# Attention's output stored as f16 halves and turned by DMA, in a graph-attention and mixture-of-experts kernel on one core

**Trace summary.** One profiled execution on the slowest core, in us unless ns is written; L12 is line 12 of the kernel. 1 busy time (PEld: TensorE's weight loads), 2 busy tenths in 40 slices (PEclk: granted clock), 3 DMA queues, 4 the chain that ended last, 5 costly groups with the idle time before them and its releaser, 6 DMA issues. The chain is left out here.

```text
span 2377.6 us, 63082 instructions
## 1 busy us (share of the span) xinstructions
PE 2109.2 (89%) x23837; PEld 1718.9 (72%) x23838; DVE 1920.0 (81%) x4444; ACT 1769.1 (74%) x2572; POOL 725.4 (31%) x614
## 2 busy tenths in 40 slices
PE   3959999999999999999999999999999956517993
PEld 2636888888888888888888888888878844416882
DVE  4638999999999999999999999999999938573444
ACT  2447989898998989898998989898998843403441
POOL 3002223232322223232222323222232339105771
PEclk9978999999999999999999999999999979558997
DMA  5772233323333333332333233332332145405666
GB/s 138 177 211 64 77 97 82 99 80 86 97 84 91 83 90 85 96 91 75 99 82 98 79 87 97 84 91 79 95 83 53 29 165 182 121 0 112 152 147 212
DMA packets 190092, 240.82 MB, mean 101 GB/s; under 512 B 78752, under 2 KB 146080, under 8 KB 189600
## 3 DMA queue, kind: packets, MB, share of 16 engines
q1 hardware_dynamic: 177488, 207.87, 32.8%
q0 software_dynamic: 8832, 26.22, 3.7%
q10 hardware_dynamic: 3536, 3.41, 0.4%
HBM read 141.09 MB, written 29.49 MB: 72 GB/s over the span
## 5 line engine op out<-in xcount | busy, mean ns | idle before, releaser
L648 ACT ACTIVATE prob<-scores 128x768 f32<-128x768 f32 (+1 forms) x832 | 726.4, 873 | 41.3 <-PE scores L721 26.1
L719 PE MATMUL scores<-Q,K 128*128 128x256 f16 x2704 | 737.9, 273 | 0.2 <-ACT prob_hl L650 0.2
L720 PE MATMUL scores<-Q,K 128*128 128x256 f16 x2704 | 737.6, 273 | 0.0
L650 ACT ACTIVATE prob_hl<-scores 128x768 f16<-128x768 f32 (+1 forms) x832 | 730.0, 877 | 0.0
L562 DVE TENSOR_TENSOR prob_hl<-prob,prob_hl 128x768 f16<-128x768 f32 (+1 forms) x624 | 651.9, 1045 | 59.9 <-ACT prob_hl L650 59.9
L735 PE MATMUL outp<-V,prob_hl 128*128 128x129 f16 x5408 | 586.8, 222 | 3.8 <-DVE prob_hl L562 2.1
L737 PE MATMUL outp<-V,prob_hl 128*128 128x65 f16 x5408 | 563.9, 194 | 0.0
L549 DVE CUSTOM_DVE_ANT_0 ring<-ring,mask 128x512 f32<-128x512 f32 (+1 forms) x784 | 499.0, 672 | 64.2 <-PE ring L698 58.0
L735 PEld LDWEIGHTS outp<-V,prob_hl 128*128 128x128 f16 x5408 | 487.9, 97 | 39.2 <-POOL prob_hl L516 9.5
L698 PE MATMUL ring<-K,Q 128*128 128x512 f16 (+1 forms) x1456 | 476.9, 370 | 39.2 <-ACTq L665 24.5
L737 PEld LDWEIGHTS outp<-V,prob_hl 128*128 128x128 f16 x5408 | 483.2, 98 | 7.1
(11 more groups left out here) (181 smaller groups left out, 1960.0 us busy)
## 6 DMA issues: line engine op xcount, KB each, us to landing
K<-K SPq DMA_DIRECT2D x104, 416.0 KB, 4.0
stage<-in_adj SPq DMA_DIRECT2D x97, 416.0 KB, 3.3
stage<-in_adj_t SPq DMA_DIRECT2D x97, 416.0 KB, 4.3
stage<-in_we POOLq DMA_DIRECT2D x16, 512.0 KB, 5.1
q_dram<-qk SPq DMA_DIRECT2D x52, 128.0 KB, 2.4
K<-qk SPq DMA_DIRECT2D x52, 128.0 KB, 2.5
Q<-q_dram SPq DMA_DIRECT2D x104, 64.0 KB, 3.3
att_dram<-att SPq DMA_DIRECT2D x52, 128.0 KB, 2.2
```

The costliest lines, as they stand in the source:

```text
L648: a.activation(prob[:, g % 2, 0:cols], scores[:, g % 2, 0:cols], ACT.Exp)
L650: a.activation(prob_hl[:, g % 2, HI, 0:cols], scores[:, g % 2, 0:cols], ACT.Exp).then_inc(probs_done, 1)
L719: pe.matmul(o, K[:, h, t * P:(t + 1) * P], Q[:, parity, h, :], start=True, stop=False)
L720: pe.matmul(o, K2[:, u, t * P:(t + 1) * P], Q2[:, u, :], start=False, stop=False)
```

**Starting point.**

| what | value |
|---|---|
| time, median of 3 runs | 2380.64 us (2380.31 to 2381.4) |
| profiled execution: time, span | 2379.3 us, 2377.6 us |
| PE, DVE, ACT, POOL busy | 89%, 81%, 74%, 31% of the span |
| attention, from 140 to 1924 us: PE busy | 1737.7 of 1784 us |
| first matmul of the projection | 1936.9 us |
| last sum of the projection with x starts | 2028.1 us |
| first matmul of the experts' second layer | 2163.5 us |

**Reference program.**

```
x = x + attention(layernorm(x), adj)      # 8 heads of 64
      # softmax(q k^T / 8 - 1e16 (1 - adj)) v, then the sum over heads of att_h @ Wo_h (512 -> 256)
x = x + moe(layernorm(x))                 # gate: relu(x gw1 + gb1) gw2 + gb2, softmax, best 2 of 8 experts
      # expert: gelu(x we1 + be1) we2 + be2, (256 -> 512 -> 256), weighted and summed
```

**Modification.**

`attend` writes each output as two f16 halves, with four POOL instructions a step in place of two, and two stores a pair of steps in place of one. `mix` loads each chunk with a transposing DMA into one of six buffers and projects it straight from there; ACT's split, DVE's LO half, PE's turn and ACT's copy are gone. Small loads are issued from ACT's queue, x comes in three parts, and POOL loads and splits the experts' weights only from the 16th projected tile on. Several hardware loops in `project` and `mix` are written out.

```diff
 # attend, POOL, end of a step
                     g.wait_ge(out_copied, s + 3)
-                    g.wait_ge(stored, (s - u) * 8 + 16)
-                    g.tensor_tensor(o[:, :, 0:DK], o[:, :, 0:DK], o[:, :, DK + 1:VW], ALU.add).then_inc(att_sum, 1)
-                    g.wait_ge(att_sum, s + 1)
+                    g.tensor_tensor(o[:, :, 0:DK], o[:, :, 0:DK], o[:, :, DK + 1:VW], ALU.add).then_inc(out_chain, 1)
+                    g.wait_ge(out_chain, s * 3 + 1)
                     g.wait_ge(inv_done, s + 1)
-                    g.tensor_tensor(att[:, :, u * DK:(u + 1) * DK], o[:, :, 0:DK],
-                                    inv[:, u, :].unsqueeze(2).to_broadcast([P, 2, DK]), ALU.mult).then_inc(att_done, 1)
+                    g.wait_ge(stored, (s - u) * 16 + 32)
+                    over_dims = inv[:, u, :].unsqueeze(2).to_broadcast([P, 2, DK])
+                    g.tensor_tensor(att[:, HI, :, u * DK:(u + 1) * DK], o[:, :, 0:DK], over_dims, ALU.mult).then_inc(out_chain, 1)
+                    g.tensor_tensor(o[:, :, DK + 1:VW], o[:, :, 0:DK], over_dims, ALU.mult).then_inc(out_chain, 1)
+                    g.wait_ge(out_chain, s * 3 + 3)
+                    g.tensor_tensor(att[:, LO, :, u * DK:(u + 1) * DK], o[:, :, DK + 1:VW],
+                                    att[:, HI, :, u * DK:(u + 1) * DK], ALU.subtract).then_inc(att_done, 1)
 # mix, SyncE
-            with sp.Fori(1, CHUNKS) as c:
-                for u in range(2):
-                    sp.wait_ge(att_lo, c * 2 + u - 1)
-                    sp.dma_start(att[:, u, :], att_dram[c, :, u, :]).then_inc(att_in[u], 16)
+            for c in range(CHUNKS):
+                if c >= TURNED:
+                    sp.wait_ge(proj_done, 2 * (c - TURNED) + 2)
+                sp.dma_start_transpose(attT_in[:, c % TURNED], att_dram[c].rearrange("t p a d -> (t p) (a d)")).then_inc(att_in[c % TURNED], 16)
 # mix, POOL, ahead of the loads and splits of the experts' weights
-            g.wait_ge(x_in, 16)
+            g.wait_ge(proj_done, 16)
 # mix, DVE
-            def att_low(t, u):
-                v.wait_ge(att_hi, t + 1)
-                v.tensor_tensor(att_hl[:, u, LO, :], att[:, u, :], att_hl[:, u, HI, :], ALU.subtract).then_inc(att_lo, 1)
...
+            for (first, end), loaded in zip(X_LOADS, x_in):
+                v.wait_ge(loaded, 16)
+                for t in range(2 * first, 2 * end):
+                    v.wait_ge(proj_done, t + 1)
+                    v.tensor_tensor(x1[:, t, :], proj[:, t % 2, 0:D], x1[:, t, :], ALU.add).then_inc(x1_done, 1)
 # mix, PE
-                for part in (HI, LO):
-                    for k in range(AT):
-                        i = part * AT + k
-                        last = pe.transpose(att_tp[:, u, i * P:(i + 1) * P], att_hl[:, u, part, k * P:(k + 1) * P],
-                                            ident[:, :])
...
+                pe.wait_ge(att_in[c % TURNED], 16 * (c // TURNED + 1))
+                if t >= 2:
+                    pe.wait_ge(x1_done, t - 1)
                 for n, (ap, wp, k) in enumerate((ap, wp, k) for k in range(AT) for ap, wp in TERMS):
-                    last = pe.matmul(proj[:, u, 0:D], attT[:, u, i * P:(i + 1) * P], wo[:, wp, k, :],
+                    last = pe.matmul(proj[:, u, 0:D], attT_in[:, c % TURNED, ap * AT + k, u * P:(u + 1) * P], wo[:, wp, k, :],
```

More of the change, by code:

```diff
@@ L60 @@
 LOADS = ((0, 5), (5, 10), (10, CHUNKS))
+X_LOADS = ((0, 3), (3, 8), (8, CHUNKS))
+TURNED = 6
 GROUPS = [4, 3, 3, 3, 3, 3, 3, 4]
@@ L81, in by_twos @@
 def by_twos(eng, body):
-    with eng.Fori(0, CHUNKS // 2) as two:
+    for two in range(CHUNKS // 2):
         for i in range(2):
@@ L102, in moments_of @@
             v.wait_ge(sem, 16)
-            with v.Fori(first, end) as c:
+            for c in range(first, end):
                 for u in range(2):
@@ L182, in over_ahead @@
         whole(c, c)
-    with eng.Fori(0, TURNS) as two:
+    for two in range(TURNS):
         for i in range(2):
@@ L265, in _ @@
                 normal.turn(sp, c, c)
-            with sp.Fori(0, TURNS) as two:
+            for two in range(TURNS):
                 for i in range(2):
@@ L388, in attend @@
         out_sb = sb("out_sb", [P, 2, 2, VW], F32)
-        att = sb("att", [P, 2, 2 * DK], F32)
+        att = sb("att", [P, 2, 2, 2 * DK], F16)
         inv = sb("inv", [P, 2, 2], F32)
@@ L411, in attend @@
         lo_done, pool_lo_done = sem("lo_done"), sem("pool_lo_done")
-        out_copied, inv_done, att_done, att_sum, stored = (sem("out_copied"), sem("inv_done"), sem("att_done"),
-                                                           sem("att_sum"), sem("stored"))
+        out_copied, inv_done, att_done, out_chain, stored = (sem("out_copied"), sem("inv_done"), sem("att_done"),
+                                                           sem("out_chain"), sem("stored"))
         block = ctx.enter_context(nc.Block())
@@ L500, in pair_of_steps @@
                 sp.wait_ge(att_done, step + 4)
-                sp.dma_start(att_dram[c, :, :, bass.ds(pair * 2 * DK, 2 * DK)], att[:, :, :]).then_inc(stored, 16)
-            sp.sem_inc(stored, 16)
+                for part in (HI, LO):
+                    sp.dma_start(att_dram[c, :, :, part, bass.ds(pair * 2 * DK, 2 * DK)].rearrange("t p d -> p t d"),
+                                 att[:, part, :, :]).then_inc(stored, 16)
+            sp.sem_inc(stored, 32)
             over_pairs(sp, pair_of_steps)
-            sp.wait_ge(stored, 16 + 16 * CHUNKS * PAIRS)
+            sp.wait_ge(stored, 32 + 32 * CHUNKS * PAIRS)
             sp.wait_ge(stage_in, 32 * ((CHUNKS - 1) * H + 1))
@@ L828, in mix @@
         hid_hl = sb("hid_hl", [P, 2, 2, MT * C], F16)
-        att = hid[:, 0, :].rearrange("p (u n) -> p u n", u=2)
-        att_hl = hid_hl[:, 0, :, :].rearrange("p a n -> p (a n)").rearrange("p (u a n) -> p u a n", u=2, a=2)
         attT = sb("attT", [P, 2, 2 * AT * P], F16)
-        assert MT * C == 2 * AT * P
         relu = sb("relu", [P, 2, P], F32)
@@ L842, in mix @@
         xT = xT_or_facts[:, 0:TILES * 2 * KT * P].rearrange("p (t a k n) -> p t a k n", a=2, k=KT, n=P)
+        attT_in = xT_or_facts[:, 0:TURNED * 2 * AT * C].rearrange("p (s a n) -> p s a n", s=TURNED, n=C)
         above = sb("above", [P, 2, TILES, E, E], F32)
@@ L893, in mix @@
         hid_ps = ps("hid_ps", [P, 2, MT * C], F32)
-        att_tp = hid_ps[:, 0, :].bitcast(F16).rearrange("p (u n) -> p u n", u=2)
         proj = ps("proj", [P, 2, 512], F32)
@@ L904, in mix @@
         turned_in = [sem("norm1_turned0"), sem("norm1_turned1")]
-        x_in, small_in, const_in = sem("x_in"), sem("small_in"), sem("const_in")
-        stage_in, att_in = [sem("stage_in0"), sem("stage_in1")], [sem("att_in0"), sem("att_in1")]
+        small_in, const_in = sem("small_in"), sem("const_in")
+        x_in = [sem(f"x_in{i}") for i in range(len(X_LOADS))]
+        stage_in, att_in = [sem("stage_in0"), sem("stage_in1")], [sem(f"att_in{i}") for i in range(TURNED)]
         small_hi, small_lo, consts = sem("small_hi"), sem("small_lo"), sem("constsm")
         w_split, w_hi = sem("w_split"), sem("w_hi1")
-        att_hi, att_lo, att_turned, att_t, proj_done, x1_done = (sem("att_hi"), sem("att_lo"), sem("att_turned"),
-                                                                 sem("att_t"), sem("proj_done"), sem("x1_done"))
+        proj_done, x1_done = sem("proj_done"), sem("x1_done")
         relu_in, relu_hi, relu_lo, logit_done = sem("relu_in"), sem("relu_hi"), sem("relu_lo"), sem("logit_done")
@@ L949, in over_tiles @@
         def over_tiles(engine, body):
-            with engine.Fori(0, CHUNKS - 1) as c:
+            for c in range(CHUNKS - 1):
                 for u in range(2):
@@ L1080, in _ @@
             v.tensor_tensor(smallw[:, LO, :], small32[:, :], smallw[:, HI, :], ALU.subtract).then_inc(small_lo, 1)
-            def att_low(t, u):
-                v.wait_ge(att_hi, t + 1)
-                v.tensor_tensor(att_hl[:, u, LO, :], att[:, u, :], att_hl[:, u, HI, :], ALU.subtract).then_inc(att_lo, 1)
[L1086 to L1100, removed]
+            for (first, end), loaded in zip(X_LOADS, x_in):
[3 more added lines that the diff above has]
+                    v.tensor_tensor(x1[:, t, :], proj[:, t % 2, 0:D], x1[:, t, :], ALU.add).then_inc(x1_done, 1)
+                    v.wait_ge(x1_done, t + 1)
+                    v.bn_stats(stats[:, t, :], x1[:, t, :]).then_inc(norm["stats"], 1)
             normal.moments_of(v, [])
@@ L1257, in _ @@
         def _(a):
-            a.wait_ge(small_in, 64)
-            a.activation(ident[:, :], eye32[:, :], ACT.Copy)
-            a.activation(smallw[:, HI, :], small32[:, :], ACT.Copy).then_inc(small_hi, 1)
[L1262 to L1276, removed]
+            a.dma_start(small32[:, 0:AT * D].rearrange("p (k n) -> p k n", k=AT), w_o).then_inc(small_in, 16)
+            a.dma_start(small32[:, AT * D:AT * D + KT * P].rearrange("p (k n) -> p k n", k=KT), gw1).then_inc(small_in, 16)
```

(32 more changed lines are left out.)

**Outcome.** Change in run time: +3.4%.

The changed kernel takes 2463.3 us (median of 4 runs, 2461.66 to 2467.22) against 2381.02 us for the kernel before on the same chip: a ratio of 1.0345, with a 95% interval of 1.0332 to 1.0358. It is slower by 82 us. The profiled execution has a span of 2459.6 us, against 2377.6 us.

The account below looks back on a forecast made before the run. The prediction took attention to be bound by PE in a fixed order, with POOL on its path at the turn of a step. Its sum was 2381 + 83 - 13 = 2451 us, given as 2450 us, range 2405 to 2480 us.

Parts of the forecast that it names:

- POOL's chain at the turn of a step has next to no slack: Attention, group 1's LO half: POOL ends it at 1013.53 us, PE begins the product needing it at 1013.59 us.
- Each step grows by about 0.8 us, 83 us in all: Attention: two more POOL instructions make the chain about 0.85 us longer; PE has little idle time to absorb it; 104 steps.
- the hand-over: Attention, POOL's output chain: one hand-over of about 0.1 us, the gap between sum and scaling, counted within about 0.85 us.
- The projection ends some 40 us earlier: Behind attention: without splitting and turning, the projection takes 45 to 55 us by DMA, where it lasted 92 us.
- Splitting the experts' weights beside the gate costs the gate about 30 us: Layer norm and gate, 50 us before: 76 us of POOL splitting falls there and slows SBUF-only DVE work.
- the slowing of one subtraction in the projection: Basis for the gate's loss: DVE's subtraction averaged 1875 ns beside POOL's splitting, 686 ns in the gate without it.
- 10 us were forecast: Behind attention: gain left of the projection's 40 us after the gate takes about 30 us longer.
- Written-out loops save 3 us: Loops written out in the changed kernel: perhaps 3 us gained, counted with 10 us in the 13 us taken off.

**Why the prediction was right, and what was off in it.**

The kernel became slower because two more POOL instructions stand at the end of each attention step, ahead of an instruction for which PE waits. The forecast of 2450 us, with a range of 2405 to 2480 us, said so, and the time was 2463.3 us. The forecast was 70 us more than before and the profiled executions show 82: the attention took some 5 us more than was forecast, and what was to be gained around it came out smaller. Step by step:

- *POOL's chain at the turn of a step has next to no slack.* This held, and it is the main cause of the outcome. PE's waits for POOL's half of the first POOL group went from 1.5 us in 6 waits to 92.3 us in 103, and attention grew by 88.3 us. With the same POOL instructions placed behind the work that PE waits for, and the store moved so that it held up no loads, attention took 1712.6 us, as before the change, and the kernel 2381.0 us. So neither the added POOL work nor the smaller stores cost anything that could be seen by being done: what cost was their place.
- *Each step grows by about 0.8 us, 83 us in all.* The measured growth is 0.857 us a step. The term that was mis-sized is the hand-over, put at about 0.1 us. Besides the one hand-over that was counted, the gap between the sum and the scaling went from 0.08 to 0.24 us, with one wait more in it and the semaphore's count worked out anew, and the sum itself took 1.08 us in place of 0.99 us, in the one step that was read of each profile. With that wait moved ahead of the sum the gap was 0.16 us, and attention 7.4 us shorter. What makes the other 0.08 us of the gap was not tried. On the other side PE did not lose all of it: the chain from the sum's start to the start of that half grew by 1.11 us in those steps, from 1.42 to 2.53 us, and PE stood idle for 0.87 us.
- *The projection ends some 40 us earlier.* It ended 37.7 us earlier, measured from the last output of attention.
- *Splitting the experts' weights beside the gate costs the gate about 30 us.* It cost 32.8 us. With the splitting left out, and the loads of the weights kept, layer norm and gate took 57.1 us in place of 89.3, and the kernel 2431.34 us. DVE's subtraction of 128x512 halves took 1050 ns on average beside the splitting and 685 ns without it, and the centring of x 1176 ns against 405. The forecast carried over the slowing of one subtraction in the projection; in the gate the centring was slowed most and that subtraction less. Its 30 us is also less than its own ratio gives: DVE's three groups of instructions there were busy for 25.9 us before, and slowed as 1875 to 686 ns they would have been 45 us longer; they came to 60.8 us, 34.9 us longer. So who slows whom was right, and that the amount came so near was in part luck. With the projection's 37.7 us, 4.9 us were gained here, where 10 us were forecast.
- *Written-out loops save 3 us.* The stretch up to the first output of attention, in which only written-out loops differ, was 2.7 us shorter. The loops written out behind attention were not tried by themselves.

The Trainium skill, "SBUF — State Buffer", section "Who interferes with whom", says that a DVE instruction with two inputs in SBUF contends with a GpSimd (POOL) instruction that reads SBUF, and one in a two-port mode with GpSimd as well; that the one that issues first keeps the shared access for its whole instruction while the other is blocked; and that DVE instructions with at most one SBUF input outside those modes are not touched. The trace agrees on who is spared: the sum of the projection (PSUM) with x took 424 to 426 ns in all 26 tiles with POOL's splitting beside the last of them, and 423 to 426 ns where the splitting was left out. It agrees on the two subtractions, which were slowed and whose inputs both lie in SBUF; the centring has one input there, and no run here shows in which mode it ran. On the length the rows go further in places: two centrings were held for one POOL instruction each, 4.09 us together, but a subtraction of 128x128 halves that takes 0.29 us alone took 3.08 us, up to the end of the second of two POOL instructions that followed one another.

The tail as a whole gained 3.6 us behind attention (-37.7, +32.8 and +1.3 us), so little is left of the projection's gain. With the output off the chain, where the gate took 93.8 us, the change comes out even: 2381.0 us against 2381.9 us for the kernel before in the same runs.

**What to carry to other kernels.**

An engine that is busy for a third of the span can still be on the critical path for 3 us in each step: look at what its next instruction feeds, and compare that instruction's end with the start of the one that needs it, before adding work to the engine. Put output work behind the instruction that the bottleneck waits for, and then check which queue stands behind that output: a store that waits in the same queue as the next step's loads turns the lateness into a load wait. Work moved off one stage falls on another; ask which instructions there share something with it.

**What was not expected of the hardware.**

- A store that waits for POOL cost far more than the chain: with the output instructions moved and the store left in its place, PE waited 177.9 us for loads behind it, and attention took 1994 us (2200.9 - 206.6), which is 19.4 us a step. The rest is PE's own: it was busy for 1796.2 us, against 1699.0 us without these waits, at a granted clock of 0.94 against 1.00. In a step that was read, the clock was 1.00 (2.4 GHz) before PE stood idle for 4 us, and 0.50 (1.2 GHz) in the 3.6 us behind it.
- POOL's sum of the output's parts took 1.06 us at the median right behind ACT's copy, where DVE's subtraction of a group was running in the step that was read, and 0.41 us when it was placed behind group 3's half; there the second multiplication took 1.11 us at the median, where it had taken 0.40 us. So a long instruction did not vanish from POOL's chain, another one became long. That it is DVE's work at that moment that decides which was not tried.
- A wait more between two dependent POOL instructions, on a semaphore long reached, was worth about 0.08 us: with it moved ahead of the first of them, the gap fell from 0.24 to 0.16 us.
- Layer norm and gate beside POOL's splitting took 89.3, 94.2, 93.8 and 100.0 us in four kernels whose code for that stage is the same (the last is the one whose loads waited behind the store); without the splitting it was 57.1 us. Why the four differ was not tried.
